# Eight v projections of an attention layer moved between rotation rounds and ahead of the first scores

## What was changed

Before, no v projection is issued until all eight rounds are; four token tiles then come ahead of the first score tile, two more after the third, and the other ten one at a time between the score tiles. After, pairs 0 to 3 are projected behind rounds 4 to 7, pairs 4 and 5 ahead of the first score tile, and the last four token tiles behind the score tiles m = -28, -24, -20 and -16. The eight pairs go to banks 7, 4, 7, 4, 7, 0, 7, 6 instead of 0 and 1 in turn; a pair waits until the copies of `min(n - 1, 5)` pairs are done. ScalarE copies pairs 0 to 2 in the rounds 5 to 7 and pair 3 behind the last round's high part; pairs 4 to 7 follow the last round's middle part. The copy of the first row maxima moves behind the last `copy_v`. GpSimd adds the bias of four pairs, not five, before it splits the first maxima, and of the other four after.

```diff
--- before.py
+++ after.py
@@ -64,9 +64,9 @@
 MAG_AT = (3, 5, 7, 9)
 INVERT_AT = (3, 8, 13)
 FIRST_STEP = 8
-AHEAD = 3
 WARM = 2
 EARLY_V = 6
+V_SLOTS = (-28, -24, -20, -16)
 HALF = ST // 2
 BY_DMA = NT - 1
 MROWS = 3
@@ -193,7 +193,7 @@
         pv = bank(6)
         turn = bank(7).bitcast(BF16)[:, 0:P]
         projected = [bank(0), bank(1), bank(2), bank(6)]
-        vp = [bank(0), bank(1)]
+        vp = [bank(n) for n in (7, 4, 7, 4, 7, 0, 7, 6)]
         gu = bank(0, 4)
         hTp = [bank(4).bitcast(F16), bank(5).bitcast(F16)]
         op = [bank(4 if t > 2 and t % 2 else 5)[:, 0:D] for t in range(NT)]
@@ -489,6 +489,17 @@
             for _ in range(WARM):
                 pe.matmul(bank(7), osb[:, 0:P], osb[:], start=True, stop=True)
 
+            def project_v(t):
+
+                n, g = t // 2, t % 2
+                if g == 0:
+                    ge(pe, v_copied, min(n - 1, 5))
+                for kt in range(KT):
+                    mm = pe.matmul(vp[n][:, g * D:(g + 1) * D], xT[:, t // 4, kt, t % 4 * P:(t % 4 + 1) * P],
+                                   wv[:, kt, :], start=(kt == 0), stop=(kt == KT - 1))
+                if g == 1:
+                    mm.then_inc(vproj, 1)
+
             for n in range(PROJ):
                 c, a = n // 2, n % 2
                 pe.wait_ge(ld_xT[c], 16)
@@ -499,17 +510,10 @@
                         mm = pe.matmul(projected[2 * a + e], wqk[:, a, kt, e * P:(e + 1) * P], xT[:, c, kt, :],
                                        start=(kt == 0), stop=(kt == KT - 1))
                     mm.then_inc(proj, 1)
-
-            def project_v(t):
-
-                n, g = t // 2, t % 2
-                if g == 0:
-                    ge(pe, v_copied, n - 1)
-                for kt in range(KT):
-                    mm = pe.matmul(vp[n % 2][:, g * D:(g + 1) * D], xT[:, t // 4, kt, t % 4 * P:(t % 4 + 1) * P],
-                                   wv[:, kt, :], start=(kt == 0), stop=(kt == KT - 1))
-                if g == 1:
-                    mm.then_inc(vproj, 1)
+                if n >= PROJ // 2:
+                    pe.wait_ge(ld_v, 32)
+                    for t in range(2 * (n - PROJ // 2), 2 * (n - PROJ // 2) + 2):
+                        project_v(t)
 
 
             def max_scores(i, k, m, at):
@@ -554,21 +558,17 @@
                 mm.then_inc(pv_done, 1)
 
 
-            pe.wait_ge(ld_v, 32)
             pe.wait_ge(proj_used, PROJ - 1)
-            for t in range(4):
+            for t in range(PROJ, 2 * EARLY_V):
                 project_v(t)
             for m in range(-TILES, -FIRST_STEP):
                 max_scores(0, 0, m, lambda d: 0)
-                since = m + TILES - AHEAD
-                if since == -1:
-                    for t in range(4, EARLY_V):
-                        project_v(t)
-                if since > 0 and since % 2 == 1 and EARLY_V + since // 2 < NT:
-                    project_v(EARLY_V + since // 2)
+                if m in V_SLOTS:
+                    pe.wait_ge(proj_used, PROJ)
+                    project_v(2 * EARLY_V + V_SLOTS.index(m))
                 if m == -TILES // 2 + 3:
                     pe.wait_ge(consts, 3)
-                    pe.wait_ge(proj_used, PROJ)
+                    pe.wait_ge(v_copied, PROJ - 1)
                     turn_negm(0, 0)
             pe.wait_ge(v_copied, PROJ)
             pe.wait_ge(ones, 2)
@@ -731,17 +731,17 @@
 
                 act.wait_ge(vproj, n + 1)
                 act.activation(v[:, :, 2 * n:2 * n + 2, :].rearrange("p k g n -> p g k n"),
-                               vp[n % 2].rearrange("p (g k n) -> p g k n", g=2, k=KT), ACT.Copy).then_inc(v_copied, 1)
+                               vp[n].rearrange("p (g k n) -> p g k n", g=2, k=KT), ACT.Copy).then_inc(v_copied, 1)
 
             for n in range(PROJ + 1):
                 if n == PROJ:
-                    copy_v(1)
+                    copy_v(PROJ // 2 - 1)
                 if n > 0:
                     act.wait_ge(rest, n)
                     act.wait_ge(rest_odd, n)
                     act.activation(two(part[(n - 1) % 4][:, MID[0]]), two(rot[(n - 1) % 4][:, 1]), ACT.Copy).then_inc(mid, 1)
-                if n == PROJ - 1:
-                    copy_v(0)
+                if PROJ // 2 < n < PROJ:
+                    copy_v(n - PROJ // 2 - 1)
                 if n < PROJ:
                     act.wait_ge(rotated_even, n + 1)
                     act.wait_ge(rotated_odd, n + 1)
@@ -768,11 +768,12 @@
                 act.wait_ge(sum_moved[h], 16 * (i + 1))
                 act.activation(osb[64 * h:64 * h + 64, :], pv[64 * h:64 * h + 64, :], ACT.Copy).then_inc(o_ready, 1)
 
-            for n in range(2, PROJ):
-                if n == PROJ - 1:
-                    copy_rows(0, 0)
+            for n in range(PROJ // 2, PROJ):
                 copy_v(n)
-                cast_weights(n - 2)
+                cast_weights(n - PROJ // 2)
+            copy_rows(0, 0)
+            cast_weights(4)
+            cast_weights(5)
 
 
             def x1_high(t):
@@ -1174,7 +1175,7 @@
                 tiles_v = v[:, :, 2 * n:2 * n + 2, :].rearrange("p k g n -> p g k n")
                 bias = bv[:].rearrange("p (o k n) -> p o k n", o=1, k=KT).to_broadcast([P, 2, KT, P])
                 pool.tensor_tensor(tiles_v, tiles_v, bias, ALU.add).then_inc(v_done, 1)
-                if n == 4:
+                if n == 3:
                     split_max(0, 0)
             pool.wait_ge(v_done, PROJ)
             pool.wait_ge(ones, 2)
```

## The computation

```python
x = hidden_state                                    # (2, 1024, 256) f32
q, k = rope(x @ Wq + bq), rope(x @ Wk + bk)         # 16 heads of 16
v = x @ Wv + bv
attn = softmax(q @ k.T / 4) @ v
x = layernorm(x + attn @ Wo + bo)
h = silu(gate) * up                                 # gate, up = x @ ternary(w_gate_up).T
x = layernorm(x + rms_norm(h) @ ternary(w_proj).T)
```

## Baseline

| | |
|---|---|
| time, median of 3 runs | 553.6 us (553.35 to 556.32) |
| profiled execution, its own time | 553.93 us |
| span of the profile | 552.1 us |
| TensorE (PE) busy | 526.4 us, 95% |
| VectorE (DVE) busy | 469.1 us, 85% |
| ScalarE (ACT) busy | 395.8 us, 72% |
| GpSimd (POOL) busy | 207.1 us, 38% |
| mean granted TensorE clock | 0.991 of full speed |

### Profiler output for the unedited kernel

The page is one execution under the profiler, slowest core; times in us unless marked ns, Lnnn a source line. Parts: engine busy times, 40 slices in busy tenths (PEclk is TensorE's granted clock), DMA queues, the critical chain, the costliest instruction groups (busy, mean ns, idle before and its releaser), DMA issues.

```text
span 552.1 us, 8851 instructions
## 1 busy us (share of the span) xinstructions
PE 526.4 (95%) x2860; PEld 203.0 (37%) x2860; DVE 469.1 (85%) x843; ACT 395.8 (72%) x712; POOL 207.1 (38%) x406
## 2 busy tenths in 40 slices
PE   8975999999999999999999999999999999999994
PEld 3333622322333223332223332332333345566653
DVE  4998999998989989899898998989884358899976
ACT  6434546878788787887888878888778766565562
POOL 0666701233543335433354243440062112444333
PEclk9997999999999999999999999999999999999998
DMA  8968623402023020230202303120410017676673
GB/s 278 363 166 226 170 42 99 120 9 64 13 57 67 8 64 21 48 69 9 63 24 45 69 7 63 28 43 11 105 29 7 11 25 124 136 141 128 124 141 90
DMA packets 64942, 45.68 MB, mean 83 GB/s; under 512 B 44800, under 2 KB 58496, under 8 KB 64896
## 3 DMA queue, kind: packets, MB, share of 16 engines
q1 hardware_dynamic: 64896, 45.11, 35.3%
HBM read 24.45 MB, written 8.52 MB: 60 GB/s over the span
## 4 chain that ended last, share of the span: by engine, by line
PE 79%; DVE 12%; issue 3%; DMA 2%; ACT 1%; POOL 1%; SPq 0%; DVEq 0%; POOLq 0%; ACTq 0%
PE psum L552 23%; PE psum L538 22%; PE psum L523 20%; PE psum L639 5%; PE psum L509 2%; PE psum L622 2%; DMA probs<-probs 2%; DVE mx L889 2%; DVE resid L869 2%; PE psum L499 2%; DVE probs L1012 2%; DVE stage L1004 1%; PE psum L600 1%; DVE probs L869 1%; PE psum L490 1%
## 5 line engine op out<-in xcount | busy, mean ns | idle before, releaser
L889 DVE TENSOR_REDUCE mx<-psum 128x1 f32<-128x512 f32 x512 | 320.2, 683 | 36.1 <-PE psum L523 34.2
L820 ACT ACTIVATE probs<-psum 128x512 f32<-128x512 f32 x512 | 273.8, 596 | 74.7 <-PE psum L538 73.3
L523 PE MATMUL psum<-stage 96*128 96x512 bf16 x512 | 192.2, 382 | 7.3 <-DVE mx L889 3.5
L538 PE MATMUL psum<-stage 99*128 99x512 bf16 x512 | 192.4, 382 | 1.6 <-ACT probs L820 1.6
L552 PE MATMUL psum<-probs,vst 128*32 128x512 f32 x1024 | 140.5, 605 | 0.0
L538 PEld LDWEIGHTS psum<-stage 99*128 99x128 bf16 x512 | 49.4, 97 | 149.5 <-ACT probs L820 94.3
L523 PEld LDWEIGHTS psum<-stage 96*128 96x128 bf16 x512 | 49.6, 98 | 70.8 <-DVE mx L889 38.7
L639 PE MATMUL psum<-wT,stage 128*128 128x512 bf16 x256 | 58.2, 379 | 0.0
L1161 POOL TENSOR_TENSOR tq<-tsign 128x512 bf16<-128x512 bf16 x12 | 13.9, 1156 | 73.3 <-ACT tsign L830 73.3
L1124 POOL CAST negm<-nm 128x8 bf16<-128x8 f32 x32 | 6.1, 191 | 83.7 <-DVE nm L905 83.7
L552 PEld LDWEIGHTS psum<-probs,vst 128*32 128x32 f32 x1024 | 20.7, 108 | 45.4 <-ACT probs L820 33.9
(11 more groups left out here) (89 smaller groups left out, 506.0 us busy)
## 6 DMA issues: line engine op xcount, KB each, us to landing
stage<-qk_parts SPq DMA_DIRECT2D x32, 192.0 KB, 3.8
stage<-qk_parts SPq DMA_DIRECT2D x32, 128.0 KB, 4.1
qk_parts<-part SPq DMA_DIRECT2D x8, 384.0 KB, 4.9
qk_parts<-wT SPq DMA_DIRECT2D x8, 384.0 KB, 4.7
early<-x_t SPq DMA_DIRECT2D x4, 512.0 KB, 8.2
attn<-w_gu SPq DMA_DIRECT2D x1, 2048.0 KB, 14.1
stage<-qk_parts SPq DMA_DIRECT2D x32, 64.0 KB, 4.1
resid<-x SPq DMA_DIRECT2D x2, 1024.0 KB, 6.8
```

The costliest lines, as they stand in the source:

```text
L523: pe.matmul(scores[turn_of(m)], qst[0:KROWS, kk, h, t * P:(t + 1) * P], kst[0:KROWS, kk, h, half * CH:(half + 1) * CH], start=True, stop=T ...
L538: pe.matmul(scoresT[bank_of(i, m)], kst[0:KROWS + MROWS, kk, h, key * P:(key + 1) * P], qst[0:KROWS + MROWS, kk, h, c * CH:(c + 1) * CH], ...
L820: act.activation(probs[:, m % 8, :], scoresT[bank_of(i, m)], ACT.Exp, scale=SCALE).then_inc(exp_done, 1)
L889: dve.tensor_reduce(mx[:, h, c // 2, c % 2:c % 2 + 1], scores[turn_of(m)], AX_X, ALU.max).then_inc(sc_used, 1)
```

## Measured

Change in run time: +0.68%.

The changed kernel takes 558.37 us (median of 20 runs, 555.59 to 561.20) where the kernel before, in 20 runs beside it, takes 554.29 us (553.35 to 556.34). The ratio, which is worked out from all the runs and not from the two medians, is 1.0068, 95% interval 1.0056 to 1.0081: slower by 3.8 us (the medians lie 4.1 us apart). The profiled execution took 559.88 us with a span of 558.0 us, so it is one of the longer ones, 5.9 us above the profile of before.

What follows compares the result with a forecast made beforehand. VectorE was taken as the limit where the change acts. A net delay of about 0.4 us when step 0 begins, plus some 0.2 us for a stretch at half clock, gave 554.2 us, between 552.5 and 557.0 us.

Steps and rivals of the forecast that it cites:

- Pairs 0 to 3 fit in TensorE's idle time and do not hold VectorE up: Behind rotation rounds 4 to 7: v projections, 3.69 us per two pairs, fit TensorE's idle time without delaying VectorE's rounds.
- Pairs 4 and 5 take 3.69 us and end near 50.7: Ahead of the first score: pair 4 waits for bank 7 until about 47.0 us; first reduction near 51.1 instead of 48.69.
- 0.9 us comes back by faster reductions: Between the first scores and step 0: 29 VectorE reductions at 0.616 us take 17.9 us where they took 18.8.
- About 0.2 us for a stretch at half clock: Before step 0: some 0.2 us added for a stretch at half clock, as the sparse stretch before had (0.50).
- The strongest way to be slower: TensorE's clock at 0.50 during pairs 4 and 5: about 7.4 us instead of 3.69, time near 557.7 us.
- The steps behind are unchanged: From step 0 on: the steps take as long as before, so no gain or loss there.

## Review

### Why the prediction was wrong

The forecast was 554.2 us, 0.6 us above the 553.6 us then known. The kernel became 0.68% slower, 558.37 us against 554.29. The main cause: the new order makes TensorE wait for copies of v three times in its way to the first scores (3.25, 1.92 and 2.25 us), and it falls to half clock (granted 0.50) behind the waits and in the thin stretch ahead of step 0, so that work on the path takes up to twice as long. With v in other banks, so that the first two waits go and one wait ahead of the first score takes their place, and with matmuls of zeros in the waits that are left and between the last score tiles ahead of step 0, the ratio to before is 1.0004 (0.9992 to 1.0017) instead of 1.0068.

- **Pairs 0 to 3 fit in TensorE's idle time and do not hold VectorE up: failed, and first.** The sum looked at TensorE's time only, and not at the bank. Pair 2, the third of the eight pairs of v tiles, writes bank 7, which pair 0 fills, and ScalarE copies pair 0 only behind the middle part of round 4, at 36.94 us, while TensorE was done with round 6 at 34.4. TensorE idled 3.25 us, its clock fell to 0.50 at about 38.3 us, pair 2 took 3.16 instead of 1.89 us and round 7, the last, 4.13 instead of 3.60. VectorE waited twice for round 7 (1.05 and 0.34 us) and left the rounds 1.3 us late, 0.5 of which it had been before the first v projection. With pairs 2 and 3 in banks of their own the rounds ran without a wait, so that in time the pairs do fit; and with pair 2 in its old bank but matmuls of zeros in its wait VectorE was not held up either, so it was the clock behind the wait that did it.
- **Pairs 4 and 5 take 3.69 us and end near 50.7: mis-sized.** They started at 48.39, 1.4 us later than forecast, and took 5.38 us, 1.7 more, at half clock for the larger part. The first reduction came at 54.02, where 51.1 was forecast and 48.69 was before. With the waits kept but filled with matmuls of zeros, the first reduction came at 50.74 and 51.13 us in two kernels: at full clock the new order does what was forecast of it.
- **0.9 us comes back by faster reductions: failed.** VectorE ran at its pace for 16 tiles (9.76 us, 0.61 each), but then step 0 began at half clock (72.4 to 79 us, 0.50) and VectorE waited 1.53 us. The 29 reductions from the sixth on took 19.8 us (60.24 to 80.04), where 17.9 was forecast and 18.8 was measured before: a loss of 1.0 us in place of a gain. In the two kernels that kept the clock at 1.00 they took 18.2 and 18.1 us, so that 0.6 to 0.7 of the 0.9 us came.
- **About 0.2 us for a stretch at half clock: the term that was mis-sized most.** With the clock at 1.00 from 24 to 84 us, and the same order, the lag at the third head's maxima was 0.15 and 0.44 us in two kernels, against 5.76 us in the changed kernel's profiled execution; counted from 19 us, ahead of the change, it was 0.42 and 0.30 against 5.28. So almost 5 us there went with the low clock, in an execution 1.5 us longer than the median. The 20 runs of the changed kernel go the same way: with a mean clock of 0.992 it took 555.59 to 556.09 us (3 runs), with 0.981 it took 560.50 and 561.20 us. From the one to the other the time at half clock, 2 x (1 - clock) x span, grows by 12.4 us, and the span by 4.9 us: 0.40 us for each. That is no fixed price: with v in other banks the kernel took 553.81 to 554.70 us at a mean clock of 0.987 (3 runs), where the changed kernel took 557.22 to 558.13 (3 runs). So the waits, and where the low clock falls, count beside its sum.
- **The strongest way to be slower was named, and it happened.** It priced half clock on pairs 4 and 5 at 557.7 us. The mechanism was right, the place only in part: of the 3.7 us priced there 1.7 came there, and the rest of the loss in round 7, between the scores and in step 0. That the time came near 557.7 us is in part luck.
- **The steps behind are unchanged: right.** From the third head's maxima to the end of the span it is 467.25 us before and 467.4 after.

The Trainium skill, page "TensorE: Matmul & The Clock Gate", section "HAM oscillation — how this bites in real kernels", describes a kernel in which TensorE waits between bursts and starts each burst at the low clock, and charges the time at half clock at one half. This case agrees on the work itself: eight v instructions took 1.89 us at full clock and 3.62 us in the stretch at 0.50 before the change. The runs of the changed kernel cost a little less than one half, 0.40 us for each microsecond at the lower level.

What stays open: the times gave back less than the traces did. With the clock held at 1.00 in the changed order, the two kernels took 556.57 and 556.34 us, ratios 1.0044 and 1.0027, though at the third head's maxima they were 0.15 and 0.44 us behind. In their profiles 2.6 and 1.0 us were lost behind that point, in part in a wait of 0.98 us for the row maxima's DMA in a late step. The kernel with other banks and matmuls of zeros lost 2.4 us there, the one with other banks alone 0.7, and the changed kernel 0.1, in one execution each. Whether the matmuls of zeros, the order or chance brings that is not settled. Other banks alone, with a mean clock no higher than in the changed kernel (0.983 to 0.988 against 0.981 to 0.992), brought the ratio to 1.0013 (0.9995 to 1.0031), so that the shares of waiting and of clock in the 3.8 us are not settled either. That without both nothing of the loss can be measured is shown; the kernel that shows it had less low clock in the first 84 us than the kernel before (3.4 us against 6.8), so that a small cost of the new order by itself could hide in its 1.0004.

### What to carry to other kernels

Before work is put into an engine's gaps, see for each piece which buffer it writes and when the reader of its earlier use gets to it in its own order; a gap that is long enough is not a gap that is open. A new wait of TensorE can cost more than its length, as the work behind it can run at half clock. Other banks, with which two of the waits go and one comes ahead of the first score, gave most of the loss back here (ratio 1.0013 instead of 1.0068), matmuls of zeros alone, in the same order, only a part (1.0044 and 1.0027). Where a time varies more than before from run to run, set each run's granted clock beside it before looking for a cause in the order.

### What the runs showed of the hardware

- The clock fell in step 0 although TensorE had no long idle time ahead of it: from 68 to 72 us it was busy 59 to 77% of each microsecond by the profile, no pause there was longer than 0.31 us, and at about 72.4 us the granted clock went to 0.50. With one 128x512 bf16 matmul of zeros behind each of the last score tiles ahead of step 0, it stayed at 1.00 there in three kernels; in a fourth, which had them too, it went to 0.50 at 66.8 us, behind a wait of 0.96 us for a DMA.
- The matmuls of zeros read one constant tile of zeros, and with them in all the waits the granted clock stayed at 1.00 from 24 to 84 us in two kernels.
- The changed kernel's mean granted clock lay between 0.981 and 0.992 from run to run, and its times spread with it: 555.59 to 561.20 us in 20 runs, where the kernel before spread from 553.35 to 556.34.
